# Two scaled f16 parts of A in place of three bfloat16 parts in a gated recurrence

### What is the reference?

```python
def step(carry, xs):                      # 256 steps in sequence, B = 16, D = 256
    r, state = carry
    qt, kt, vt = xs                       # q = layernorm(x), k = v = ctx
    r = decay * r + kt * vt
    retained = (qt * r).reshape(B, D)
    inp = retained @ Wi.T + bi
    gate = sigmoid(inp @ Wg.T + bg)
    blended = gate * state + (1.0 - gate) * inp
    state = tanh(blended @ A.T + inp @ Bm.T)
    return (r, state), state @ Wo.T + bo
x = x + outs                              # all time steps
# _bitlinear: activations rounded to 8 bits a row, weights to -1, 0 or 1 times their mean magnitude
h = silu(_bitlinear(y, w_gate)) * _bitlinear(y, w_up)   # y = layernorm(x), INNER = 1024
x = x + _bitlinear(h, w_down)
```

### What was edited?

A is multiplied by a power of two and held in two f16 parts instead of three bfloat16 parts. The power is found on the chip: VectorE takes the largest magnitude of A in each partition, one small matmul with ones adds these over the partitions, and VectorE makes the factors from the exponent bits of the sum. Bm and half of A are multiplied by the same factor, now by ScalarE; half of A was made by VectorE before. The tanh of each step undoes the factor by a scale read from a column. The high part of the state now meets 2 parts of A instead of 3 (the low part meets 2, as before). In the phase of a tile VectorE loses the copy to `stats_seen`, and `normalise` now stands before the third quarter of `up`, not behind it. The declarations of tiles and semaphores are left out below.

```diff
--- before.py
+++ after.py
@@ -22,8 +23,12 @@
 LN_EPS = 1e-5
 CLIP = 1e-5
 QMAX = 127.0
-KEPT_UNIT = 4096.0
-A_PARTS = 3
+A_PARTS = 2
+A_TOP, KEPT_TOP = 14, 12
+KEPT_UNIT = 2.0 ** KEPT_TOP
+EXPONENT_BITS, EXPONENT_ONE = 0x7F800000, 1 << 23
+SUM_LOW, SUM_HIGH = 2.0 ** -40, 2.0 ** 100
+SUM_COLUMN = 8
 MAX_PARTS = ((0,), (1,), (2, 3))
 MAGIC = 12582912.0
 F16_MAGIC = 1536.0
@@ -70,12 +75,15 @@
         bi_sb, bg_sb, bg_half, decay_sb = (sb(n, [P, KB]) for n in ("bi_sb", "bg_sb", "bg_half", "decay_sb"))
         a_half = sb("a_half", [P, KB, DIM])
         bo_sb = sb("bo_sb", [P, DIM])
-        a_part = [sb(f"a_part{n}", [P, KB, DIM], BF16) for n in range(A_PARTS)]
+        a_part = [sb(f"a_part{n}", [P, KB, DIM], F16) for n in range(A_PARTS)]
         a_rest = [sb(f"a_rest{n}", [P, KB, DIM]) for n in range(A_PARTS)]
         w_f32 = [sb(f"w_f32_{m}", [P, 2 * INNER]) for m in range(3)]
         w_q = [sb(f"w_q_{m}", [P, 2 * INNER], BF16) for m in range(3)]
         wgate_q, wup_q = (w_q[m][:, :].rearrange("p (k n) -> p k n", k=KB) for m in range(2))
         wdown_q = w_q[2][:, :].rearrange("p (j n) -> p j n", j=JB)
+        a_tops, a_sum, z_factor, a_factor, half_factor, z_unit = (
+            sb(n, [P, 1]) for n in ("a_tops", "a_sum", "z_factor", "a_factor", "half_factor", "z_unit"))
+        a_power = sb("a_power", [P, 1], I32)
         abs_junk = sb("abs_junk", [P, INNER])
         w_abs_sum = sb("w_abs_sum", [P, 2 * 3])
         w_total, w_mean, w_scale = (sb(n, [P, 3]) for n in ("w_total", "w_mean", "w_scale"))
...
@@ -328,6 +338,17 @@
                 nc.scalar.activation(w_half(w_q, piece // 2, piece % 2), w_half(w_f32, piece // 2, piece % 2), ACT.Copy,
                                      bias=-MAGIC).then_inc(w_ready, 1)
 
+            def scale_weights():
+
+                act.wait_ge(attn_w[2], 16)
+                act.wait_ge(z_factored, 1)
+                nc.scalar.activation(bm_sb[:, :, :], bm_sb[:, :, :], ACT.Copy,
+                                     scale=z_factor[:, 0:1]).then_inc(bm_scaled, 1)
+                act.wait_ge(attn_w[3], 16)
+                act.wait_ge(half_factored, 1)
+                nc.scalar.activation(a_half[:, :, :], a_sb[:, :, :], ACT.Copy,
+                                     scale=half_factor[:, 0:1]).then_inc(a_halved, 1)
+
             def silu(tile, n, step):
 
                 after(act, g_done[n], tile)
@@ -347,8 +368,10 @@
 
                             after(act, wo_done, now, 2)
                         after(act, z_done[s], now)
-                        nc.scalar.activation(state[b][:, :, s, :], z[b][:, :, s, :],
-                                             ACT.Tanh).then_inc(state_done[s], 1)
+                        if p == 0 and s == 0:
+                            act.wait_ge(z_unit_done, 1)
+                        nc.scalar.activation(state[b][:, :, s, :], z[b][:, :, s, :], ACT.Tanh,
+                                             scale=z_unit[:, 0:1]).then_inc(state_done[s], 1)
                     if (p, s) in SUM_AT:
                         sum_weights(SUM_AT.index((p, s)))
                     if (p, s) in CAST_AT:
@@ -368,6 +391,7 @@
                         if p == -1:
                             nc.scalar.activation(bg_half[:, :], bg_sb[:, :], ACT.Copy,
                                                  scale=0.5).then_inc(bg_halved, 1)
+                            scale_weights()
                     if s == 2 and active(norm_tile):
 
                         after_dma(act, ctx_loaded, norm_tile)
@@ -433,10 +457,33 @@
                 dve.wait_ge(mask_done, KB)
                 dve.wait_ge(state_zero, 2)
 
+            def scale_of_a():
+
+                dve.wait_ge(attn_w[3], 16)
+                nc.vector.tensor_reduce(a_tops[:, :], a_sb[:, :, :].rearrange("p k n -> p (k n)"), AX.X, ALU.max,
+                                        apply_absolute_value=True).then_inc(a_topped, 1)
+                dve.wait_ge(a_totalled, 1)
+                nc.vector.tensor_scalar(a_sum[:, :], down_bank[:, SUM_COLUMN:SUM_COLUMN + 1], SUM_LOW, SUM_HIGH,
+                                        ALU.max, ALU.min).then_inc(a_summed, 1)
+                dve.wait_ge(a_summed, 1)
+                nc.vector.tensor_scalar(a_power[:, :], a_sum[:, :].bitcast(I32), EXPONENT_BITS, None,
+                                        ALU.bitwise_and).then_inc(a_powered, 1)
+                dve.wait_ge(a_powered, 1)
+                nc.vector.tensor_scalar(z_factor[:, :].bitcast(I32), a_power[:, :], -1.0,
+                                        float((2 * 127 + A_TOP + KEPT_TOP) * EXPONENT_ONE), ALU.mult,
+                                        ALU.add).then_inc(z_factored, 1)
+                nc.vector.tensor_scalar(z_unit[:, :], a_power[:, :].bitcast(F32), 2.0 ** -(A_TOP + KEPT_TOP), None,
+                                        ALU.mult).then_inc(z_unit_done, 1)
+                dve.wait_ge(z_factored, 1)
+                nc.vector.tensor_scalar(a_factor[:, :], z_factor[:, :], 1.0 / KEPT_UNIT, None,
+                                        ALU.mult).then_inc(a_factored, 1)
+                nc.vector.tensor_scalar(half_factor[:, :], z_factor[:, :], 0.5, None,
+                                        ALU.mult).then_inc(half_factored, 1)
+
             def split_a():
 
-                dve.wait_ge(attn_w[3], 16)
-                nc.vector.tensor_scalar(a_rest[0][:, :, :], a_sb[:, :, :], 1.0 / KEPT_UNIT, None,
+                dve.wait_ge(a_factored, 1)
+                nc.vector.tensor_scalar(a_rest[0][:, :, :], a_sb[:, :, :], a_factor[:, :], None,
                                         ALU.mult).then_inc(a_scaled, 1)
                 dve.wait_ge(a_scaled, 1)
                 for n in range(A_PARTS):
@@ -446,7 +493,6 @@
                                                 ALU.subtract).then_inc(a_rest_done, 1)
                         dve.wait_ge(a_rest_done, n)
                     nc.vector.tensor_copy(a_part[n][:, :, :], a_rest[n][:, :, :]).then_inc(a_part_done, 1)
-                nc.vector.tensor_scalar(a_half[:, :, :], a_sb[:, :, :], 0.5, None, ALU.mult).then_inc(a_halved, 1)
 
             def prepare_weights(what, n):
 
@@ -526,11 +572,13 @@
                         up_quarter(h_tile, 0)
                         max_part(h_tile, 0)
                         up_quarter(h_tile, 1)
-                    if s == 1 and active(h_tile):
-                        max_part(h_tile, 1)
-                        up_quarter(h_tile, 2)
-                    if s == 1 and active(next_tile):
-                        normalise(next_tile)
+                    if s == 1:
+                        if active(h_tile):
+                            max_part(h_tile, 1)
+                        if active(next_tile):
+                            normalise(next_tile)
+                        if active(h_tile):
+                            up_quarter(h_tile, 2)
                     if s == 2:
                         if active(h_tile):
                             up_quarter(h_tile, 3)
@@ -548,7 +596,6 @@
                         if active(back_tile):
 
                             after(dve, stats2_done, back_tile)
-                            nc.vector.tensor_copy(stats_seen[:, :], stats2[:, 0:1])
                             nc.vector.bn_aggr(mv2[:, :], stats2[:, :]).then_inc(mv2_done, 1)
                     if s == 3:
                         if active(h_tile):
@@ -650,6 +697,7 @@
                     if s == 7 and active(norm_tile) and p != FIRST_PHASE:
                         norm_statistics(norm_tile)
                 if p == -2:
+                    scale_of_a()
                     split_a()
             phases(phase)
 
@@ -670,9 +718,9 @@
                                             moving[:, k, :], start=(start and k == 0), stop=True, skip_group_check=True)
                 return last
 
-            def step_products(tile, s, kept_part, parts):
-
-                for part in range(parts):
+            def step_products(tile, s, kept_part):
+
+                for part in range(A_PARTS):
                     for n in range(KB):
                         for k in range(KB):
                             last = nc.tensor.matmul(z[tile % 2][:, n, s, :], a_part[part][:, k, n * P:(n + 1) * P],
@@ -709,9 +757,9 @@
                             pe.wait_ge(a_part_done, A_PARTS)
 
                         after(pe, hi_done[s], now)
-                        step_products(now, s, kept_hi, A_PARTS)
+                        step_products(now, s, kept_hi)
                         after(pe, lo_done[s], now)
-                        step_products(now, s, kept_lo, A_PARTS - 1).then_inc(z_done[s], 1)
+                        step_products(now, s, kept_lo).then_inc(z_done[s], 1)
                     if s == 0 and active(front_tile):
                         if p == -1:
                             pe.wait_ge(attn_w[0], 16)
@@ -719,6 +767,10 @@
 
                         after(pe, hq_t_done, last_tile)
```

(13 more changed lines are left out.)

### What did one profiled run look like?

One profiled execution on the slowest core, in us unless ns is written; L12 is line 12 of the kernel. 1 busy time (PEld: TensorE's weight loads), 2 busy tenths in 40 slices (PEclk: granted clock), 3 DMA queues, 4 the chain that ended last, 5 costly groups with the idle time before them and its releaser, 6 DMA issues. The chain is left out here.

```text
span 443.8 us, 18540 instructions
## 1 busy us (share of the span) xinstructions
PE 416.4 (94%) x7174; PEld 362.1 (82%) x7174; DVE 351.6 (79%) x1377; ACT 232.0 (52%) x629; POOL 194.8 (44%) x586
## 2 busy tenths in 40 slices
PE   2789999999999999999999999999999999999864
PEld 1788788898898888888898888898898888898632
DVE  4676878889888888889888888889888888877563
ACT  2565455555555555555555555555545555555432
POOL 2234544545445544545445544545445544444310
PEclk9958999999999999999999999999999999999786
DMA  7711101111011111111011111111011111000000
GB/s 233 290 37 38 37 4 49 51 51 35 27 41 51 51 50 50 49 51 32 28 45 49 50 49 52 49 51 38 27 39 49 51 49 52 26 27 26 14 13 24
DMA packets 20247, 22.55 MB, mean 51 GB/s; under 512 B 2624, under 2 KB 19136, under 8 KB 19776
## 3 DMA queue, kind: packets, MB, share of 16 engines
q1 hardware_dynamic: 19584, 20.33, 14.9%
q10 hardware_dynamic: 576, 1.05, 0.7%
HBM read 17.17 MB, written 4.19 MB: 48 GB/s over the span
## 5 line engine op out<-in xcount | busy, mean ns | idle before, releaser
L350 ACT ACTIVATE state<-z_bank 128x32 f32<-128x32 f32 x256 | 50.6, 198 | 176.8 <-PE z_bank L678 172.8
L678 PEld LDWEIGHTS z_bank<-kept_hi,a_part 128*128 128x128 bf16 x3072 | 110.1, 96 | 32.0 <-DVE kept_hi L478 23.2
L678 PE MATMUL z_bank<-kept_hi,a_part 128*128 128x16 f16 x3072 | 115.6, 170 | 5.5 <-DVE kept_hi L478 5.4
L209 POOL TENSOR_TENSOR kept<-state,scaled_gate 128x32 f32<-128x32 f32 x192 | 51.0, 265 | 141.6 <-ACT state L350 136.3
L678 PE MATMUL z_bank<-kept_lo,a_part 128*128 128x16 f16 x2048 | 89.8, 170 | 1.6 <-POOL kept_lo L213 1.3
L489 DVE TENSOR_TENSOR h<-h,u_bank 128x256 f32<-128x256 f32 x128 | 53.2, 417 | 39.3 <-PE u_bank L683 38.9
L678 PEld LDWEIGHTS z_bank<-kept_lo,a_part 128*128 128x128 bf16 x2048 | 69.4, 96 | 3.4 <-POOL kept_lo L213 1.9
L478 DVE TENSOR_TENSOR kept_hi<-state,scaled_gate 128x32 f16<-128x32 f32 x256 | 48.1, 188 | 25.1 <-ACT state L350 18.1
L213 POOL TENSOR_TENSOR kept_lo<-kept,kept_hi 128x32 f16<-128x32 f32 x192 | 51.5, 268 | 37.1 <-DVE kept_hi L478 24.8
L498 DVE TENSOR_REDUCE h_max<-h 128x1 f32<-128x256 f32 (+1 forms) x96 | 48.6, 506 | 1.5 <-issue 0.3
L337 ACT ACTIVATE h<-g_bank,gu_step 128x512 f32<-128x512 f32 x64 | 44.0, 688 | 10.4 <-PE g_bank L683 10.2
(11 more groups left out here) (80 smaller groups left out, 710.3 us busy)
## 6 DMA issues: line engine op xcount, KB each, us to landing
x_in<-x SPq DMA_DIRECT2D x32, 128.0 KB, 2.2
ctx_in<-ctx_t SPq DMA_DIRECT2D x32, 128.0 KB, 2.3
x_res<-x SPq DMA_DIRECT2D x32, 128.0 KB, 2.2
out<-x_out SPq DMA_DIRECT2D x32, 128.0 KB, 1.7
w_f<-w_gate SPq DMA_DIRECT2D x1, 1024.0 KB, 5.2
w_f<-w_up SPq DMA_DIRECT2D x1, 1024.0 KB, 7.2
w_f<-w_down SPq DMA_DIRECT2D x1, 1024.0 KB, 9.2
wg_sb<-wg ACTq DMA_DIRECT2D x1, 256.0 KB, 3.5
```

The source lines that it names most:

```text
L209: ops.tensor_tensor(kept[:, :, :], state_before(eng, tile, s), scaled_gate[tile % 2][:, :, s, :], ALU.mult).then_inc(kept_done[s], 1)
L350: nc.scalar.activation(state[b][:, :, s, :], z[b][:, :, s, :], ACT.Tanh).then_inc(state_done[s], 1)
L678: last = nc.tensor.matmul(z[tile % 2][:, n, s, :], a_part[part][:, k, n * P:(n + 1) * P], kept_part[:, k, :], start=False, stop=True, skip ...
```

### What were the times without the change?

| | before |
|---|---|
| time, median of 3 runs | 446.36 us (445.68 to 447.1) |
| the profiled execution's own time | 445.62 us |
| its span in the profile | 443.8 us |
| PE busy, matmuls | 416.4 us (94%), 7174 |
| PEld busy | 362.1 us (82%) |
| DVE busy | 351.6 us (79%), 1377 instructions |
| ACT busy | 232.0 us (52%) |
| POOL busy | 194.8 us (44%) |
| matmuls with the high part of the kept state | 3072 |
| matmuls with the low part | 2048 |
| ACT, 128x1024 activation with its scale in a column (`h_round`) | 1142 ns mean |
| mean granted TensorE clock | 0.965 of full speed |

### Did it help?

Faster: a run takes 2.9% less time than it did.

| | before | after |
|---|---|---|
| time, median | 446.73 us (445.68 to 447.29, 4 runs) | 433.4 us (433.11 to 434.49, 4 runs) |
| span of the profiled execution | 443.8 us | 432.6 us |

The ratio is 0.9709, with a 95% interval from 0.9682 to 0.9735: the kernel is 13.3 us faster. 423.5 us was forecast, with a range from 417 to 431.

The account below looks back on a forecast made before the run. The prediction took the order of TensorE's work to bound the middle of the run. Its terms: 446.4 - 26.6 (1024 matmuls) + 6 (chain, tanh, VectorE) - 3 (order, copy) + 0.7 (start) = 423.5 us, range 417 to 431.

Parts of the forecast that it names:

- what one matmul costs: TensorE's step products mid-run: about 0.026 us each, from twelve high-part matmuls taking 0.31 us and eight low-part 0.20 us.
- the deduction: Mid-run steps: 6 us of the 26.6 us saving lost to the tanh-to-tanh chain, the tanh's column scale and nearly full VectorE.
- this limit and its 1.31 us: Recurrence chain, tanh to next tanh: 1.31 us, which the shortest steps, 1.38 us falling to 1.28, would meet.
- the waits of TensorE for the high part: TensorE mid-run: 54 waits, 14.9 us in 340 us, partly from `normalise` and a quarter of `up`; 3 us may return.
- the new preparation: Kernel start: maximum, small matmul and exponent operations precede the split of A, 0.7 us lost once.

### Why was the prediction right and wrong?

It was right that the kernel gets faster and about what one matmul costs: the steps that TensorE holds gave the 0.10 us of four matmuls at 0.026 us. It was wrong on the size: 13.3 us came off where 22.9 were forecast (446.4 to 423.5 us), and 433.4 us lies above the range, which ended at 431.

**The main cause.** The prediction took TensorE as the limit of nearly every step, so that 1024 matmuls at 0.026 us are worth 26.6 us, and took off only 6 us for the chain from tanh to tanh, the longer tanh and VectorE's work together. That deduction is the term that failed. With the two f16 parts alone (old order of VectorE, tanh's scale a constant) the kernel took 436.75 us, 10.0 us less than 446.7: 16.6 of the 26.6 us, 62%, went into waits. With the 5.2 us that the tanh's column cost, the deduction was 21.8 us and not 6. TensorE was busy 94% of the span before, but in five of the eight steps of a tile another chain ended together with its portion, nearly so, or (from 1 to 2) later, and only the other three passed the 0.10 us on (for instance 1.59 to 1.49 us from step 2 to 3). What held the five once four matmuls were gone:

- From 1 to 2, VectorE's order: the third quarter of `up` waits for a TensorE product, and `normalise` and then the next kept product waited behind it. 1.92 us with 20 matmuls a step, 1.92 with 16.
- From 3 to 4, the second layernorm, which is VectorE's statistics, GpSimd's reciprocal root and VectorE's `y`, one behind the other: with VectorE's maximum over half of `h` cut to 16 columns nothing moved (427.81 us beside 428.22; these runs have a constant as tanh's scale), because VectorE then waited 0.45 us for GpSimd's reciprocal root. With that wait gone too, and a short maximum over `y`, the step fell from 1.46 to 1.38 us.
- From 4 to 5, VectorE beside GpSimd: VectorE's `y_round` ended 0.15 us after GpSimd's 0.73 us copy to `x_out`, however early it started (0.35 us long, or 0.55 us when it came earlier), and the kept product stood behind it. With the copy cut to 16 columns `y_round` took 0.34 us, the step fell from 1.49 to 1.39 us and the kernel from 427.26 to 424.14 us. The copy follows GpSimd's low part of step 4, and that follows the kept product, which had itself slipped behind the layernorm's `y`: it starts 0.37 us behind its tanh (65.61 to 65.98 us of the span, constant scale) and not 0.23 (203.09 to 203.32 before). With `y` freed from its wait (both maxima short) it started 0.23 us behind again, and this step fell to 1.39 us beside the whole copy. So, by the traces, this step became longer (1.40 to 1.49 us) when TensorE got less to do. This holds with a constant as the scale; in the changed kernel the kept product starts 0.32 us behind the tanh in 21 of 22 tiles, as early as the longer tanh lets it, and the column alone in the kernel before made this step 1.48 us too. The two holds hide each other.
- From 6 to 7 and from 7 to 0, the chain tanh, kept product, low part on GpSimd, last eight matmuls. They gave 0.06 and 0.01 us, and the 0.09 us of the longer tanh is paid there in full (1.32 to 1.41 and 1.45 to 1.54 us). The prediction saw this limit and its 1.31 us (1.32 measured from 6 to 7), but counted it for the shortest steps only; from 7 to 0 the chain needs 1.45 us, since the kept product starts 0.30 us behind its tanh there and not 0.23, and the next tanh 0.46 us behind the first low-part matmul and not 0.40 (means of 22 tiles, constant scale); 0.30 and 0.46 us before the change too. Why is not shown.

On the copy's hold over `y_round`: "SBUF — State Buffer" of the Trainium skill, section "SBUF: two separate sides", says that VectorE in a 2-port mode and GpSimd take a shared port pair as an exclusive lock for a whole instruction, and the other fully blocks. The ends, 0.14 to 0.16 us apart in nearly every tile read, agree in kind: `y_round` isn't slowed in proportion but ends with the copy. A free one takes 0.34 us, more than 0.15, so part of it isn't held, or runs ahead of the hold; that, and which mode `y_round` ran in, no trace here shows.

**The tanh's scale from a column.** It was put at 0.05 us a step. Measured: 287 ns in place of 198, 0.09 us, and only in some steps. Back to a constant, the changed kernel took 428.22 us and not 433.4, 5.2 us less; put into the kernel before, the column cost 6.4 us (453.07 us). The steps from 6 to 7 and from 7 to 0 carry it in the changed kernel, 0.09 us each in every tile, 32 times 0.18 us or 5.8 us. "ScalarE: Activation LUTs" of the Trainium skill, section "What ACT_TABLE_LOAD costs", gives about 93 ns for each column operand; the two traces agree with 89 ns.

**VectorE's order.** `normalise` before the third quarter of `up`, and one copy less, were put at 3 us and were worth more: 6.1 us alone in the kernel before (440.56 us), 10.2 us in the changed one (443.6 us with the old order). So the order, under-priced, hid a part of the error in the deduction. The forecast read the waits of TensorE for the high part, 14.9 us in 340 us, and put 0.1 us a tile on the new order without a row for it. In the timeline `normalise` takes 0.32 us of issue on the way to the next kept product, once a tile, and 0.32 us came back.

Step by step: 446.7 - 10.0 (parts) - 8.5 (order and one copy less, 436.75 to 428.22) + 5.2 (column) = 433.4 us. The sum closes by construction, since each term is the difference of two runs that follow each other; taken in another order the terms differ (the order is worth 6.1, 8.5 or 10.2 us).

**The start.** 0.7 us was forecast for the new preparation. The first step products of the recurrence started at 18.43 us of the span after and 18.63 us before, which looks like nothing lost. But over all the profiles they started at 18.4 to 19.1 us with the new preparation (eight kernels, mean 18.8) and at 18.0 to 18.6 us with the old one (three kernels, mean 18.3): about 0.5 us later, so the term was about right. The first two tiles took 31.4 us in the profile after and 29.1 us before. Windows of the profile from 20 to 40 us, before and then after (columns: stretch, its length, busy us of the engines with their counts, granted clock, DMA share, GB/s):

```profile
20.00:30.00 10.00, 8.97 (x133) 8.22 (x132) 6.83 (x25) 6.10 (x18) 2.71 (x7) 0.69 0.15 42
30.00:40.00 10.00, 8.71 (x144) 7.93 (x144) 6.95 (x23) 5.66 (x14) 5.13 (x13) 0.63 0.13 35
```

```profile
20.00:30.00 10.00, 8.61 (x107) 7.81 (x107) 5.63 (x20) 4.92 (x14) 2.51 (x7) 0.50 0.17 45
30.00:40.00 10.00, 8.21 (x93) 7.35 (x93) 6.52 (x20) 6.22 (x14) 4.64 (x11) 0.52 0.10 29
```

TensorE had been busy 9.5 us of the first 20 before and 9.7 us after. The granted clock after is 0.50 and 0.52, the lower of its two levels (1.2 GHz) nearly throughout, where before it was 0.69 and 0.63, part of the stretch at 2.4 GHz. That is not a lasting property of the change: of two kernels with the same start, that with the constant scale had 0.68 from 20 to 30 us and a first tile of 14.97 us, and that with the short maximum over `h` 0.50 and 16.66 us. What of it falls on the change stays open; the spans of the other three executions of the changed kernel, 431.2 to 431.8 us, lie below the profiled 432.6. In the profiles of the other nine kernels these two tiles took 28.3 to 31.0 us, the two with the old preparation 30.5 and 31.0, so a single pair of profiles doesn't settle 2 us here.

### What carries over to other kernels?

When the busiest engine shares its order with a recurrence, work taken from it is worth its time only where no other chain ends together with it: measure each step between two fixed points, tanh to tanh here, and ask for each what else was nearly late; 0.10 us off TensorE in eight steps gave 0.32 us and not 0.83. Look at a VectorE instruction whose duration varies while its end keeps a fixed distance from the end of a GpSimd instruction: that is a wait which no view lists as one. And when two things hold the same step, as the longer tanh and the copy did here, taking one away shows nothing until the other is gone. A factor moved into a column of an instruction on the chain is not free (5.2 us here), so fold it in elsewhere if it can be known before.

### What did the runs show of the hardware?

- A column as the scale of a 128x32 tanh made it 287 ns in place of 198, and the next ScalarE instruction started 0.19 us behind the tanh's start, not 0.10.
- VectorE's `y_round` (128x256, one scale column) took 0.34 us beside a GpSimd copy of 16 columns and 0.54 us, once 0.73 us, beside one of 256, with its end 0.15 us after the copy's end. VectorE's 128x1 operations beside the same copy stayed at 0.14 to 0.21 us.
- Weights in f16 loaded as fast as in bfloat16: 97 ns a load of those for the high part after, 96 ns before, and eight products of 128x16 were issued in 0.20 us in both kernels.
- Two kernels with the same instructions up to the first tiles were granted 0.68 and 0.50 of the clock from 20 to 30 us, and their first tile differed by 1.7 us.
